# Key loops of a product-key stage: two chunks picked by one VectorE instruction, table products four chunks behind the scores

## The edit

VectorE's pick takes chunks n and n+1 in one instruction, over two neighbouring PSUM banks and two neighbouring rooms in SBUF. The semaphore `picked` counts pairs. Scores and exponential of chunk n wait for the pair of n-4; a pair's pick waits for the exponential of n+1 and for the table product of n-3. The table products come four chunks behind the scores. The rank steps are hung on even chunks, and the warming matmuls at chunk 2 go from `keep(pe, 0.5, 5)` to `keep(pe, 0.9, 5)`, which is from 4 to 8 of them.

```diff
+        two = lambda a: a.rearrange("p (b c) -> p b c", b=2)
+        E2 = lambda j: two(self.GBF[:, 2 * WIDE * (j % 2):2 * WIDE * (j % 2 + 1)])
+        PK2 = lambda j: two(self.GBF[:, 2 * WIDE * (2 + j % 2):2 * WIDE * (3 + j % 2)])
+        Z2 = lambda j: two(self.bank(2 * (j % 2), 2))[:, :, 0:WIDE]
...
-        ahead, lag = 3, 3
+        ahead = 4
...
-        SIDE_STEPS, PAIR_STEPS = {1: 0, 4: 1, 7: 2, 10: 3, 13: 4}, {3: 0, 6: 1, 9: 2, 12: 3, 15: 4}
+        SIDE_STEPS, PAIR_STEPS = {0: 0, 2: 1, 4: 2, 6: 3, 8: 4}, {4: 0, 8: 1, 10: 2, 12: 3, 14: 4}
...
                         if n >= 4:
-                            pe.wait_ge(s["picked"], n - 3)
+                            pe.wait_ge(s["picked"], n // 2 - 1)
...
                     if n == 2:
-                        self.keep(pe, 0.5, 5)
+                        self.keep(pe, 0.9, 5)
...
-                        pe.wait_ge(s["picked"], m + 1)
+                        pe.wait_ge(s["picked"], m // 2 + 1)
...
                     if n >= 4:
-                        act.wait_ge(s["picked"], n - 3)
+                        act.wait_ge(s["picked"], n // 2 - 1)
...
-                for n in range(N):
+                for n in range(0, N, 2):
                     c, u = n % NC, n // NC
-                    dve.wait_ge(s["exp_ready"], n + 1)
+                    dve.wait_ge(s["exp_ready"], n + 2)
                     if n >= 4:
-                        dve.wait_ge(s["pv_ready"], n - 3)
-                    dve.scalar_tensor_tensor(PK(n), Z(n), 0.0, E(n), ALU.is_gt, ALU.mult).then_inc(s["picked"], 1)
-                    if u and c == lag + ahead:
+                        dve.wait_ge(s["pv_ready"], n - 2)
+                    dve.scalar_tensor_tensor(PK2(n // 2), Z2(n // 2), 0.0, E2(n // 2), ALU.is_gt, ALU.mult).then_inc(s["picked"], 1)
+                    if u and c == ahead + 2:
                         finish(u - 1)
```

## The computation

```python
def _L2_ffn_ref(x, Wq_pk, pk_keys, Wq, keys_table, values_table, Wo):
    ...
    kv_scores, indices = _pk(x, Wq_pk, pk_keys)
    offsets = jnp.arange(HEADS, dtype=indices.dtype) * NUM_KV
    ind = indices + offsets[None, None, :, None]
    k = jnp.einsum('bnhk,bnhkd->bnhd', kv_scores, keys_table[ind])
    v = jnp.einsum('bnhk,bnhkd->bnhd', kv_scores, values_table[ind])
    ...
```

## Where the time went without the edit

| | before |
|---|---|
| median of 3 runs | 1762.17 us (1755.97 to 1803.41) |
| profiled execution, its time | 1762.11 us |
| its span on the slowest core | 1760.6 us |
| cores | 1737.2 to 1760.6 us |
| PE busy | 1561.4 us (89%) |
| DVE busy | 1041.7 us (59%) |
| ACT busy | 763.1 us (43%) |
| mean granted clock of that core | 0.939 |
| four key loops, from first score to last table product, in the span | about 905 to 1012, 1056 to 1142, 1175 to 1277, 1360 to 1461 us |

### One profiled run, no edit

The page is one execution under the profiler, slowest core; times in us unless marked ns, Lnnn a source line. Parts: engine busy times, 40 slices in busy tenths (PEclk is TensorE's granted clock), DMA queues, the critical chain, the costliest instruction groups (busy, mean ns, idle before and its releaser), DMA issues. The chain is left out here.

```text
span 1760.6 us, 31533 instructions; the slowest of 8 cores (1737.2 to 1760.6 us)
## 1 busy us (share of the span) xinstructions
PE 1561.4 (89%) x8624; PEld 1105.7 (63%) x8624; DVE 1041.7 (59%) x3289; ACT 763.1 (43%) x1501; POOL 96.9 (6%) x301
## 2 busy tenths in 40 slices
PE   7988998899996789988579999999999999778877
PEld 4656677676675555566356666666666666556655
DVE  5657735455444654234768858867876665444534
ACT  3245552236521244423435556655655664333232
POOL 2100001100011000000201001000100000000200
PEclk9999999999998988778789999999999999998999
DMA  6300000000004100000021011112101000200000
GB/s 169 88 1 1 1 1 1 1 1 1 1 1 139 48 2 1 1 1 1 1 53 49 1 57 46 49 49 54 49 27 51 7 1 1 67 12 12 1 1 3
DMA packets 14719, 46.44 MB, mean 26 GB/s; under 512 B 2616, under 2 KB 7480, under 8 KB 13016
## 3 DMA queue, kind: packets, MB, share of 16 engines
q1 hardware_dynamic: 14552, 44.44, 8.3%
HBM read 38.14 MB, written 0.10 MB: 22 GB/s over the span
## 5 line engine op out<-in xcount | busy, mean ns | idle before, releaser
L2515 PE MATMUL psum<-hidden,tables 128*128 128x372 f32 x1024 | 402.7, 476 | 0.4 <-DVE hidden L2557 0.4
L455 PE MATMUL psum<-nothing_bf,ident_bf 124*124 124x248 bf16 x2237 | 297.2, 294 | 73.5 <-PEq L440 53.3
L455 PEld LDWEIGHTS psum<-nothing_bf,ident_bf 124*124 124x124 bf16 x2237 | 271.8, 150 | 92.4 <-issue 89.6
L2525 ACT ACTIVATE hidden<-psum 128x372 f32<-128x372 f32 x512 | 245.4, 481 | 169.3 <-PE psum L2494 154.8
L2557 DVE SCALAR_TENSOR_TENSOR hidden<-psum,hidden 128x372 f32<-128x372 f32 x512 | 272.8, 543 | 74.1 <-ACT hidden L2525 70.6
L2494 PE MATMUL psum<-score_parts,pair_of_keys 128*128 128x372 f32 x512 | 310.0, 607 | 1.2 <-PEq L440 1.2
L2515 PEld LDWEIGHTS psum<-hidden,tables 128*128 128x128 f32 x1024 | 182.9, 189 | 64.3 <-issue 4.1
L2494 PEld LDWEIGHTS psum<-score_parts,pair_of_keys 128*128 128x128 f32 x512 | 96.5, 189 | 61.9 <-issue 2.0
L449 ACT ACT_TABLE_LOAD x47 | 60.3, 1283 | 99.6 <-PEq L440 99.6
L1834 DVE TENSOR_TENSOR expert_hidden<-expert_hidden,psum 128x372 f32<-128x372 f32 x144 | 72.1, 541 | 35.3 <-ACT expert_hidden L1820 35.3
L1820 ACT ACTIVATE expert_hidden<-psum,weights_sequences 128x372 f32<-128x372 f32 x144 | 72.4, 570 | 44.6 <-PE psum L1764 44.6
(11 more groups left out here) (555 smaller groups left out, 2425.2 us busy)
## 6 DMA issues: line engine op xcount, KB each, us to landing
tables<-in_tables SPq DMA_DIRECT2D x8, 2048.0 KB, 8.3
windows<-in_x SPq DMA_DIRECT2D x12, 504.0 KB
score_parts<-score_parts SPq DMA_DIRECT2D x64, 93.0 KB, 2.2
layer_weights<-in_layers SPq DMA_DIRECT2D x5, 480.0 KB, 3.5
tables<-in_pack_late SPq DMA_DIRECT2D x1, 1872.0 KB, 7.5
weights_own<-in_pack_own SPq DMA_DIRECT2D x1, 1692.0 KB, 10.7
expert_hidden<-in_mixture SPq DMA_DIRECT2D x1, 1152.0 KB, 12.7
key_head_weights<-in_head_weights SPq DMA_DIRECT2D x4, 288.0 KB, 7.3
```

Of the source, the lines that this page charges most:

```text
L455: pe.matmul(self.bank(bank)[0:P, 0:2 * P], self.identb[:, :], self.still[:, :], start=True, stop=True)
L2515: pe.matmul(KV(u), self.TABLES[u // 2][:, 128 * c:128 * c + 128], PK(m), start=(c == 0), stop=(c == NC - 1)).then_inc(s["pv_ready"], 1)
L2525: act.activation(E(n), Z(n), ACT.Exp).then_inc(s["exp_ready"], 1)
```

## Forecast, written ahead of the run

TensorE was taken to bound the key loops, so no gain was possible; terms of 11, 8 and 6 us made 25, with some overlap 22 us slower: 1784 us, range 1765 to 1806.

## On the chip

The edit hardly moved the run time (+0.48%).

The changed kernel takes 1767.53 us (median of 16 runs) against 1761.46 us, a ratio of 1.0048 with a 95% interval of 1.0030 to 1.0065: about 8.5 us slower. The ratio is taken over the fast executions alone, without those in which a die shows a lower granted clock and takes some per cent longer, so it is not the quotient of the two medians. Loop times repeat closely between cores, so the four key loops are the better ruler.

| kernel | loop 1 | loop 2 | loop 3 | loop 4 (no ranking) | sum |
|---|---|---|---|---|---|
| before | 107.1 | 107.8 | 107.8 | 105.0 | 427.7 us |
| after | 109.8 | 109.8 | 109.5 | 106.9 | 436.0 us |

What follows compares the result with a forecast made beforehand.

Steps and rivals of the forecast that it cites:

- TensorE bounds the key loops: Key loops: TensorE is the bound, busy 106.70 of 107.00 us in the first loop; one chunk costs it 0.80 us.
- the time saved on VectorE is not on the path: Key loops: the change takes no matmul away, so time saved on VectorE gains nothing; faster by over 2% has chance 0.02.
- The pair pick: VectorE's pick of 744 columns: estimated 0.93 to 0.95 us, from 0.28 at 124 columns and 0.55 at 372.
- The steady chain: Key loops, scores to freed bank: 2.47 to 2.49 us, about 0.09 too long every two pairs, 11 us in all.
- Rank steps: Between pair picks: 0.6 to 0.9 us of rank steps in 0.66 us; 0.45 us lost per tile, 18 tiles, 8 us.
- Starts and ends of the loops: Four key loops: first and last products wait for a pair instead of one chunk, 0.8 us each, 6 us.
- The longer warming: Loop starts: the extra warming matmuls fall into the wait for the first pair; no time of their own added.

## Review

### Why the prediction was wrong

What it had right: TensorE bounds the key loops, the time saved on VectorE is not on the path, so the change can only lose, and most of what it loses comes of making a score wait for a whole pair. The pair pick was put at 0.93 to 0.95 us and took 0.93. (The Trainium skill, "VectorE: DVE Perf Modes", section "The TRN2 errata", states (N + 151) / 0.96 ns for an fp32 add of two tensors on N columns, by which an estimate for 744 is 932 ns; the trace's 930 for this other operation with two inputs agrees.) But 22 us were forecast and about 8.5 were measured (ratio 1.0048, 1.0030 to 1.0065). That 1767.53 us still lies inside the stated range owes nothing to the sum, whose largest term was nothing.

The main cause of the slowdown is the pair pick: it cuts the slack between a chunk's scores and the bank that they free from 1.26 us to 0.10 us, so that what comes later than that holds TensorE. With the pair pick alone undone the four key loops fell from 436.0 to 429.6 us: 6.3 of the 8.2 us by which they had grown went, and the kernel was level with the one before (0.9996, 0.9976 to 1.0015). (A step is the 0.795 us that a chunk costs TensorE; the slack is by how much the wait for a pick may grow before TensorE loses time.) The terms, one by one:

- **The steady chain, forecast at 11 us, cost nothing.** This is the step that failed. The forecast summed the chain to 2.47 us against three steps of 2.39 and took the difference, 0.09 us for every two pairs, as lost. The chain is 2.50 us (0.15 us of it from the pick back to TensorE, put at 0.11), so the sum was right, but a matmul that queues behind others is recorded as started some 0.21 us before it holds up anything: a score that started 0.12 us late had a record shorter by the same 0.12 us, and the pair of chunks still took 1.59 us. A delay put ahead of the pick showed the limit: 0.10 us cost nothing, 0.18 us cost 0.08 and 0.28 us cost 0.18 in every four chunks.
- **Rank steps, forecast at 8 us, cost some 1.8.** Spreading them over nine chunks of a tile instead of eight took 0.6 us off each of the first three loops and nothing off the fourth, which has no ranking. The forecast took 0.45 us lost for each of 18 tiles; the trace shows 0.1 in the mean, because of each overrun of the 0.66 us gap 0.10 us is free and most rank steps fit. Most of the 0.6 us is lost at one place of each loop, where VectorE also ends a unit (0.54 us) in the same gap. With single picks the same steps on the same chunks cost nothing.
- **Starts and ends of the loops, forecast at 6 us, cost about 3.8, but only 2.0 of it by the pair.** At the ends the products stand 0.25 us a loop for the last pair, 1.0 us in all; that one product more follows the last score costs nothing, as it is missing at the start (0.62 us at either place). At the starts of the first and the fourth loop the first pair costs 0.6 and 0.4 us more than a first single pick. Picking the first and last two chunks singly gave 2.7 us back, these 2.0 and 0.6 to 0.7 by late starts that fell elsewhere.
- **The longer warming, forecast to fall into the wait for the first pair, did so only in the first and the fourth loop.** Eight matmuls instead of four bring the fourth score 0.42 us later in every loop. In the second and third loops no pick holds the scores there, and the 0.42 us is lost, with the pair pick or without it, so this step was wrong too. In the first and fourth loops 1.0 us each is lost. With a first single pick 0.4 and 0.55 us of that are left: a wait for the first pick, as no table product stands ahead of the fifth score any more, and in the first loop 0.2 us of warming. So the 1.9 us that stay when the pair pick alone is undone are about 1.0 of warming and 0.8 of table products coming four chunks behind.
- **Not in the forecast: single operations of ScalarE and VectorE that start 0.27 or 0.34 us late,** each on a 128th record of its engine, with an 8 KB packet of an instruction queue less than 1 us behind each that cost time. The kernel before has them too (an exponential 0.28 us late at the same chunk of the fourth loop, with no mark on TensorE). The slack of 1.26 us swallowed them, that of 0.10 us does not: read place by place in the trace they cost about 0.6, 0.5, 0.3 and 0.6 us in the four loops, 2.0 us. Copies of ScalarE ahead of one exponential cost another 0.14 us in each of the first three.

0 + 1.8 + 3.8 + 2.0 + 0.4 is 8.0 us, against the 8.2 us by which the loops grew. What is shown by undoing it is the pair pick's 6.3 us; the split of the late starts is a reading of one trace. Three mends together (single picks at both ends, spread rank steps, four warming matmuls) brought the loops to 431.9 us, still 2.2 above those with the pair pick undone, mostly by the late starts that remain.

### What to carry to other kernels

One instruction over two banks saved VectorE 35 us of busy time here (272.8 to 238.0 us of picks), but it also makes the first chunk wait for the second, and both banks come free late: count the steps from the last producer to the first reuse, and do it only where the engine that gains is the bound or the ring is deep enough. When a chain of waits is compared with a step, look at how long the waiting matmul's record is: here, as long as it was longer than the shortest one of its kind (0.41 us), the engine had lost nothing. Work put in "where there is a wait anyway" must be checked at each place where it runs: here the wait was there in two loops of four. A bound engine that shows no wait may still live on slack that swallows late events elsewhere; a change that spends the slack buys those events too.

### What the runs showed of the hardware

- The recorded start of a score matmul of 372 columns lay up to 0.21 us ahead of the time at which a delay begins to cost (records of 0.62, 0.50 and 0.41 us for the same work; delays that went 0.08 and 0.18 us beyond that cost 0.08 and 0.18 us).
- Where table products follow each other alone, one takes 0.63 us (3.29 us for ten records, 2.66 for eight); a chunk of one product and one score takes 0.795 us, so a score adds only 0.17 us there, though its record is 0.62 us long. Why was not tested.
- Two single picks back to back take 0.97 to 1.00 us, the pair pick 0.93.
- ScalarE starts an operation 0.27 us late and VectorE 0.34 us at every 128th of its records in the trace, unless it was waiting then anyway: an exponential at chunk 29 of the fourth loop in both kernels, a pick at chunks 60 and 61 in the changed one. A packet of 8 KB on an instruction queue starts 0.64 to 0.99 us behind each of the nine that cost time. No run varied this.
